# A new written-out order for two cross-attention and feed-forward layers: the first two row tiles are normalised ahead of the others' statistics, and products of ones stand in the opening and in the second attention

**Profiler page.** How to read it: one execution, slowest core, us unless ns; L and a number is a source line. 1 busy time by engine, 2 the same in 40 slices (tenths; PEclk the granted TensorE clock), 3 DMA queues, 4 the chain that set the end, 5 groups by cost and what they waited for, 6 DMA issues and landing times.

```text
span 209.3 us, 3940 instructions; the slowest of 8 cores (206.7 to 209.3 us)
## 1 busy us (share of the span) xinstructions
PE 196.9 (94%) x1056; PEld 154.8 (74%) x1056; DVE 121.5 (58%) x244; ACT 93.2 (45%) x260; POOL 110.8 (53%) x133
## 2 busy tenths in 40 slices
PE   7299998999999999999999999997999999898995
PEld 7298755758556589988887888885787887777884
DVE  2646475678563279454365423117834999978652
ACT  2058868878574303376256337336442001533210
POOL 2359835755564264239777246968940047236530
PEclk9759999999999999999999999999999999999999
DMA  5998710058001340034746225661000000000023
GB/s 108 284 317 238 193 52 0 3 148 254 3 0 50 100 105 0 3 100 103 201 103 191 60 54 146 149 205 27 24 0 3 3 0 0 0 5 0 0 79 125
DMA packets 11173, 17.98 MB, mean 86 GB/s; under 512 B 1296, under 2 KB 4240, under 8 KB 11024
## 3 DMA queue, kind: packets, MB, share of 16 engines
q1 hardware_dynamic: 11152, 17.73, 30.5%
HBM read 16.68 MB, written 1.05 MB: 85 GB/s over the span
## 4 chain that ended last, share of the span: by engine, by line
PE 75%; issue 7%; DMA 6%; DVE 5%; POOL 4%; ACT 1%; SPq 1%; DVEq 0%; POOLq 0%; ACTq 0%
PE psum_rows L170 8%; PE psum_rows L171 8%; PE psum_rows L172 8%; PE psum_q L170 6%; PE psum_q L172 5%; PE psum_q L171 5%; PE psum_rows L958 4%; PE psum_tr L970 4%; DMA bias_rows<-bias 3%; PE psum_o L170 3%; DMA x_rows<-x 3%; PE psum_o L171 3%; PE psum_o L172 3%; DVE x_rows L802 2%; PE psum_o L983 2%
## 5 line engine op out<-in xcount | busy, mean ns | idle before, releaser
L454 POOL TENSOR_TENSOR fc_lo<-raw,fc_hi 128x512 fp32r<-128x512 f32 x16 | 22.6, 1413 | 13.2 <-ACT fc_hi L546 13.0
L454 POOL TENSOR_TENSOR pr_lo<-raw,pr_hi 128x512 fp32r<-128x512 f32 x16 | 21.1, 1333 | 14.5 <-ACT pr_hi L546 14.5
L496 POOL TENSOR_TENSOR probs<-exps,inv_sum 128x512 f32<-128x512 f32 x16 | 16.7, 1043 | 17.1 <-DVE inv_sum L714 14.8
L601 ACT ACTIVATE exps<-psum_rows,minus_max 128x154 f32<-128x154 f32 x64 | 24.0, 395 | 3.6 <-DVE minus_max L727 3.6
L170 PE MATMUL psum_rows<-pr_hi,h_hi 128*128 128x512 f32 x64 | 25.2, 394 | 0.0
L171 PE MATMUL psum_rows<-pr_lo,h_hi 128*128 128x512 f32 x64 | 25.0, 391 | 0.0
L172 PE MATMUL psum_rows<-pr_hi,h_lo 128*128 128x512 f32 x64 | 24.9, 389 | 0.0
L683 DVE TENSOR_TENSOR h_lo<-hidden_rows,h_hi 128x512 fp32r<-128x512 f32 x16 | 16.1, 1022 | 7.6 <-ACT h_hi L624 7.3
L460 POOL TENSOR_SCALAR var_eps<-mean_var 128x1 f32<-128x1 f32 x16 | 3.6, 227 | 31.0 <-DVE mean_var L662 30.8
L727 DVE TENSOR_REDUCE minus_max<-psum_rows 128x4 f32<-128x616 f32 x16 | 12.8, 799 | 11.5 <-PE psum_rows L958 11.5
L628 ACT CAST xt_hi<-psum_tr 128x512 fp32r<-128x512 f32 x8 | 4.7, 587 | 26.3 <-PE psum_tr L1071 26.3
(11 more groups left out here) (183 smaller groups left out, 520.3 us busy)
## 6 DMA issues: line engine op xcount, KB each, us to landing
raw<-weights SPq DMA_DIRECT2D x44, 256.0 KB, 3.2
x_rows<-x SPq DMA_DIRECT2D x4, 256.0 KB, 4.4
wv_sb<-wv SPq DMA_DIRECT2D x2, 512.0 KB, 8.0
wq_sb<-wq SPq DMA_DIRECT2D x1, 1024.0 KB, 9.6
out<-x_rows SPq DMA_DIRECT2D x3, 256.0 KB, 2.8
wk_sb<-wk SPq DMA_DIRECT2D x1, 512.0 KB, 5.9
wk_sb<-wk SPq DMA_DIRECT2D x1, 384.0 KB, 6.8
bv_rows<-bv SPq DMA_DIRECT2D x1, 256.0 KB, 6.5
```

The costliest lines, as they stand in the source:

```text
L454: nc.gpsimd.tensor_tensor(lo, raw[:, j % RAW_RING], hi.bitcast(F32), ALU.subtract).then_inc(w_lo_done, 1)
L496: nc.gpsimd.tensor_tensor(first, tile[:, :, 0:P], scale.to_broadcast([P, GH, P]), ALU.mult)
L601: ins = nc.scalar.activation(exps[:, s % 2, h * CTX:(h + 1) * CTX], score_slot(s)[:, h // 2, (h % 2) * CTX:(h % 2 + 1) * CTX], ACT.Exp, bi ...
```

**Starting point.**

| | us |
|---|---|
| time, median of 2 runs | 213.51 (211.89 and 215.13) |
| the profiled execution's own time | 210.81 |
| its span on the slowest core, core 0 | 209.3 |
| spans of the other cores | 206.7 to 209.0 |
| PE busy | 196.9, 94% of the span |
| VectorE, ScalarE, GpSimd busy | 121.5, 93.2, 110.8 |

**Computes.**

```python
x = x + L0_xattn(layernorm(x), ctx, Wq, Wkv, Wo)   # 16 heads of 32, softmax over 154 keys
h = square(relu(layernorm(x) @ W_fc.T))            # 512 -> 2048
y = h @ W_proj.T                                   # 2048 -> 512
x = x + spikes_in_5_steps(y) / 5                   # a count of thresholds that y passes
x = x + L1_xattn(layernorm(x), ctx, Wq, bq, Wk, bk, Wv, bv)   # one head of 512
x = x + (layernorm(x) @ CB.T) * (SCB / 127) + bias
```

**Change tried.** All four tables are replaced by new ones; no helper and no other line of code differs, but for two more lines of table, so that every line number behind the tables is higher by 2. The same work is done, and ten products of ones by `keep_busy` are added, and two by `warm` (12, 2 and 2 become 13, 4 and 1). The diff, cut to the places that matter:

```diff
-ORDER_PE = [("warm", 12), ("turn", "a", 0), ("warm", 2), ("turn", "a", 1), ("warm", 2), ("keys", 0), ("turn", "a", 2),
-    ("turn", "a", 3), ("first", 0, (0, 1)), ("first", 0, (2,)), ("keys", 1, 0), ("first", 1, (0, 1, 2)), ("scores", 0),
+ORDER_PE = [("warm", 13), ("turn", "a", 0), ("warm", 4), ("turn", "a", 1), ("warm", 1), ("keys", 0), ("turn", "a", 2),
+    ("first", 0, (0, 1)), ("keys", 1, 0), ("first", 0, (2,)), ("turn", "a", 3), ("keys", 1, 1), ("keys", 1, 2),
+    ("scores", 0), ("scores", 1), ("first", 1, (0, 1, 2)), ("q", 1, 0), ("q", 1, 1), ("q", 1, 2), ("scores", 2),
...
+    ("project", 1, 3), ("project", 2, 3), ("project", 4, 0), ("hidden", 7, 0), ("hidden", 7, 1), ("keep_busy", 1),
...
+    ("keep_busy", 1), ("project", 6, 0), ("hidden", 9, 2), ("project", 5, 3), ("hidden", 9, 3), ("hidden", 10, 0),
...
-    ("project", 14, 3), ("project", 15, 3), ("turn_c", 1), ("scores1", 0), ("turn_c", 2), ("turn_p", 0), ("scores1", 1),
+    ("scores1", 0), ("keep_busy", 6), ("turn_p", 0), ("scores1", 1), ("turn_c", 2), ("values", 0), ("turn_p", 1),
+    ("scores1", 2), ("turn_c", 3), ("keep_busy", 1), ("values", 1), ("turn_p", 2), ("scores1", 3), ("values", 2),
+    ("turn_p", 3), ("keep_busy", 1), ("turn_d", 0), ("values", 3), ("turn_d", 1), ("linear", 0), ("turn_d", 2),
...
-ORDER_DVE = [("stats", "a", 0), ("moments", "a", 0), ("stats", "a", 1), ("moments", "a", 1), ("stats", "a", 2),
-    ("stats", "a", 3), ("apply", "a", 0), ("moments", "a", 2), ("apply", "a", 1), ("moments", "a", 3),
+ORDER_DVE = [("stats", "a", 0), ("moments", "a", 0), ("stats", "a", 1), ("apply", "a", 0), ("moments", "a", 1),
+    ("stats", "a", 2), ("moments", "a", 2), ("apply", "a", 1), ("stats", "a", 3), ("rows_lo", "a", 0),
...
-    ("bias_x5",), ("divide_scb",), ("scale_cb", 0), ("w_lo", 36), ("w_lo", 37), ("w_lo", 38), ("w_lo", 39),
+    ("w_lo", 36), ("w_lo", 37), ("w_lo", 38), ("divide_scb",), ("v1_lo", 1), ("scale_cb", 0), ("scale_cb", 1),
+    ("w_lo", 39), ("scale_cb", 2), ("rstd", "c", 0), ("w_lo", 40), ("scale_cb", 3), ("rstd", "c", 1), ("bias_x5",),
```

More of the change, by code:

```diff
@@ L54 @@
 COPIED_BY_ACT = (("p", 0, 1), ("p", 0, 3), ("p", 1, 1), ("p", 1, 3), ("p", 2, 1), ("p", 2, 3), ("p", 3, 1), ("p", 3, 3))
-ORDER_PE = [("warm", 12), ("turn", "a", 0), ("warm", 2), ("turn", "a", 1), ("warm", 2), ("keys", 0), ("turn", "a", 2),
-    ("turn", "a", 3), ("first", 0, (0, 1)), ("first", 0, (2,)), ("keys", 1, 0), ("first", 1, (0, 1, 2)), ("scores", 0),
[L57 to L85, removed]
-    ("hidden", 13, 3), ("project", 9, 2), ("hidden", 14, 0), ("hidden", 14, 1), ("hidden", 14, 2), ("hidden", 14, 3),
-    ("project", 9, 0), ("project", 8, 1), ("hidden", 15, 0), ("hidden", 15, 1), ("hidden", 15, 2), ("hidden", 15, 3),
-    ("project", 10, 0), ("project", 11, 0), ("project", 9, 1), ("project", 12, 0), ("project", 13, 0),
-    ("project", 14, 0), ("project", 15, 0), ("project", 10, 1), ("project", 11, 1), ("project", 12, 1),
-    ("project", 13, 1), ("project", 14, 1), ("project", 15, 1), ("project", 10, 2), ("project", 8, 3),
-    ("project", 11, 2), ("project", 12, 2), ("project", 13, 2), ("project", 14, 2), ("project", 15, 2),
-    ("project", 9, 3), ("turn_c", 0), ("project", 10, 3), ("project", 11, 3), ("project", 12, 3), ("project", 13, 3),
-    ("project", 14, 3), ("project", 15, 3), ("turn_c", 1), ("scores1", 0), ("turn_c", 2), ("turn_p", 0), ("scores1", 1),
-    ("values", 0), ("turn_p", 1), ("scores1", 2), ("turn_c", 3), ("values", 1), ("turn_p", 2), ("scores1", 3),
-    ("values", 2), ("turn_p", 3), ("turn_d", 0), ("values", 3), ("turn_d", 1), ("linear", 0), ("turn_d", 2),
-    ("linear", 1), ("turn_d", 3), ("linear", 2), ("linear", 3), ("linear", 3, 1)]
```

139 lines of the change are left out of this document (85 added, 54 removed), and 9 rows, old and new, of the table ORDER_DVE.

**Effect.** Faster: a run takes 2.7% less time than it did.

| | before | after |
|---|---|---|
| median time, us | 213.10 (210.65 to 216.58, 10 runs) | 206.42 (205.79 to 232.49, 11 runs) |
| ratio | | 0.9728, 95% interval 0.9689 to 0.9766: faster |
| profiled execution | 210.81 | 206.35 |
| span of the slowest core | 209.3 (core 0) | 204.8 (core 4) |
| spans of the others | 206.7 to 209.0 | 202.1 to 203.1 |

The forecast was 207.5 us with a range of 204.8 to 211.5.

A forecast was written before the change was run, and what follows sets the result against it. TensorE bounds the kernel, busy 196.9 of 209.3 us; gains come from its idleness and low clock. 3.0 + 0.9 + 0.45 = 4.35 us gave a span of about 205.0, 206.5 us profiled, plus 1.1: 207.5 us, range 204.8 to 211.5.

The forecast's parts named there:

- took about 2.4 us too much: Opening of before: some 4.9 us of TensorE work ran at 1.2 in place of 2.4 GHz, costing about 2.4 us.
- Opening and first attention, 3.0: Opening and first attention: earlier `apply` and fewer waits give 3.65 us at full clock, less 0.6 for the clock: 3.0.
- clock term: Opening: 0.6 us taken off for a low clock, the middle between no cost and 1.2 us net.
- never falls: Opening: the clock stays full and costs nothing, 0.6 us in the better case of 206.4 us; that case's chance 0.16.
- The first rival: Opening: clock stays at 1.2 GHz until about 15 us, gain there only 1.5 us, time 209 us; chance 0.2.
- Feed-forward, 0.9: Feed-forward: the 1.5 us fc_lo wait goes, less 0.45 for two products of ones and 0.15 of waits: 0.9 us.
- the 0.15 of new waits: Feed-forward: `hidden` 14 wants the square of block 12 just when ready, 0 to 0.3 us of wait; 0.15 deducted.
- Second attention, 0.45: Second attention: earlier maximum and `turn_p` shorten waits, 0.45 us gained, with 0 and 1.0 as ends.
- they lie in that wait and cost nothing: Second attention: six products of ones, 1.3 us, fit the about 1.25 us softmax wait; at most 0.3 us cost.
- loses most of its 0.7 us: Second attention: `values` of tile 3 loses most of its 0.7 us wait, as maximum 3 and turn_p 3 come 0.45 sooner.
- The 1.1 us on top: Whole kernel: 1.1 us added to 206.5, as before's lower shown run lay 1.1 above the profiled one, giving 207.5.

The follow-up runs named there:

- more ones in the opening of before: Kernel before with 26 in place of 12 products of ones at the start, VectorE's order unchanged: 210.57 us, ratio 0.9977.
- the old second attention: Changed kernel with before's TensorE, ScalarE and VectorE order from the second attention's first turned tile on: 205.57 us, ratio 0.9710.
- the third job: Third batch of follow-up measurements, in which the kernel before was run again beside the others, at 212.98 us.
- six ones only: Changed kernel without its four single `keep_busy` products, keeping the six behind the first second-attention scores: 203.96 us, ratio 0.9642.
- the kernel with early constants: Changed kernel with `bias_x5`, `divide_scb` and `scale_cb` 0 back ahead of `w_lo` 36 on GpSimd: 210.06 us, ratio 0.9915.
- after's second measurement: The changed kernel itself, unedited, measured once more as the measure for other experiments: 206.47 us, ratio 0.9738.

**Why the prediction was right, and where it was not.**

*What bounds the kernel.* The two long waits, for the first `xn` and for fc_lo, were read rightly, and the change took them away. The clock was not: the earlier trace rows show two slices below full and not four, and the work "took about 2.4 us too much" only by itself. With the clock full throughout (more ones in the opening of before) turn b 0 came 0.3 us sooner. The change did not end the low clock either: one to three of eight cores still fell in every run.

*Opening and first attention, 3.0.* Measured 3.04 between the slowest cores, and 4.4 between the middles of eight. The first `apply` starts at 6.41 (forecast 6.45), the first query product at 11.84 on core 0 (forecast 11.6 to 12.5) but at 13.18 on core 4, the first exponential at 17.18 on core 0 and 19.56 on core 4, against 20.80. That 3.0 met 3.04 is luck: the terms inside were off, and they cancel. The middles give 4.4 us at turn b 0 where the sum without its clock term had 3.65, with 1.4 from the first attention's order where I had 0.9.

The metric goes by the slowest cores, and 4.4 + 0.9 - 2.2 is what they show. Before, core 0 (78.64) lay 0.9 us behind its middle. After, core 4 (75.60) lies 2.2 behind its own, and 2.43 behind core 0, where the clock term was 0.6. Of these 2.43 us, 0.8 are the first keys' weights, which land later (keys at 11.66 against 10.88), and about 1.6 the low clock. That term was a middle value between "never falls" and "falls", but both stand side by side: most cores never fall, one to three in every run do, and the metric is the slowest core. "Never falls", given 0.6, was right for most cores and wrong for the time. And the first keys' weights, said to land 0.5 us before they would be critical, kept TensorE waiting 1.0 us on core 0 and 1.9 on core 4: it is behind this wait that core 4 fell.

The Trainium skill, "TensorE: Matmul & The Clock Gate", "Part 4: PE-mode transpose", has it that transposes do not count as TensorE being busy for its clock. By that rule the low clock would be usual in the new opening, where three turns are nearly half of TensorE's work; but seven of eight cores kept full clock in the profiled execution, and 72 of 88 over eleven executions. In the profiled execution with the old second attention one turn stood in the softmax's wait, with 0.56 us bare behind it (1.2 with the turn counted out), and all eight cores kept full clock, where the bare wait of 1.35 us had let six fall. The trace does not bear the rule out here, though no run was made to test it. The first rival's mechanism did come on core 4, with the clock at half until 15.4 us; its time of 209 us did not, since the rest of the opening and the first attention gave more than forecast.

*Feed-forward, 0.9.* Measured 1.54. The wait of 1.5 us is gone and the two ones cost 0.42 (forecast 0.45); the 0.15 of new waits did not come, and about 0.45 us came from the rest of the new order (0.3 between cores without that wait), which I had not costed. What I missed is the coupling: left where it was, GpSimd's order would have cost 1.7 to 3.7 us on every core in the new kernel, with a fall of the clock on half of them. Keeping the constants late is worth 3.6 us of the changed kernel's time, not 0.9. But it had to come with the rest of the order: put into before by itself almost the same move (without that of `v1_lo`) made the kernel slower.

*Second attention, 0.45: the term that failed.* Measured 0.02. The step was "they lie in that wait and cost nothing" together with a `values` of tile 3 that "loses most of its 0.7 us". The first half held: the six take 1.54 us, `turn_p` follows directly, and they cost 0.18. The second did not: that wait only went from 0.7 to 0.5 us. The turn of tile 2, taken out of the softmax's wait, stands elsewhere at its full length, so that the waits of 0.3 and 0.4 us that vanished were paid for with it.

*The ones as filler.* This is the reading that was wrong in kind. I gave the six no effect, where they hold the clock: without them 215.15 us. It needed a rival, "without a gap nothing falls, with it six cores do", that I did not write; it would not have changed the sum, since the change has the ones in it.

*The time.* The span was forecast at 205.0 and is 204.8. The 1.1 us on top, taken from the scatter of before, were too much: after's runs lie within 1.1 us of each other (205.79 to 206.90) and its median 0.07 above the profiled one, while before's in the third job reach from 209.88 to 214.92. The scatter of before fits two lotteries, the clock in the opening and the wait for fc_lo: with the first ended the runs still reach from 209.18 to 212.00 (more ones in before), with both from 203.88 to 204.03 (six ones only). The change ended the second and most of the first. That turned a forecast of "same or faster, even odds" into a clear 2.7%.

**What to carry to other kernels.**

A gain far ahead in the program is kept only if what comes later keeps pace with it, the loads and the constants made from them too: undo each part of a change by itself in both kernels, before and after, since the late constants made the one kernel slower and were worth 3.6 us in the other. What a low clock costs depends on whether the other engines could have followed at the full one: in the opening 0.3 us in the kernel before, about 1.6 in the kernel after. Where a stage waits for about a microsecond, price the wait by what the clock does after it and not by its length, and fill it first with work that has to be done anyway (a turn), then with ones, as few as fit into the wait; ones where nothing waits are paid in full. Look at every core and every run: in after the time was set by a fall of the clock on one to three of eight cores.

**What the runs showed of the hardware.**

A fall of the clock in the opening or the feed-forward stage lasted 3.4 us (core 4 of after, from 12.0; core 0 of the kernel with early constants, from 142.3), or 6.8 us (core 0 of before, from 7.9). In the second attention it lasted 23.9 to 27.3 us, on six cores of one kernel and one of another, though TensorE was busy in nearly all of it; it came back in the last stage's linear product (at 200.0 us on core 0 of the kernel without `keep_busy`). What makes the difference was not tried. The load of bias took 4.0 to 6.9 us from issue to landing, on different cores of the same kernels; what sets that is not known either. And the same wait of 1.3 to 1.4 us in the same place let the clock fall on six cores and not on two; in the opening one core fell behind a wait of 1.36 us (core 1 of after's second measurement) and another did not behind 1.8 (core 5 of after). A wait of that length is a risk, not a switch.
